# An identity matrix made on the chip, and convolution weights loaded without their zeros

**Profiler page.** The page is one execution under the profiler, slowest core; times in us unless marked ns, Lnnn a source line. Parts: engine busy times, 40 slices in busy tenths (PEclk is TensorE's granted clock), DMA queues, the critical chain, the costliest instruction groups (busy, mean ns, idle before and its releaser), DMA issues.

```text
span 92.1 us, 1811 instructions; the slowest of 8 cores (90.4 to 92.1 us)
## 1 busy us (share of the span) xinstructions
PE 83.3 (90%) x724; PEld 69.8 (76%) x724; DVE 59.3 (64%) x122; ACT 45.6 (50%) x88; POOL 12.1 (13%) x22
## 2 busy tenths in 40 slices
PE   5998599999989999999999999999999999997600
PEld 5996455989889899899998958767687798695300
DVE  0006524759998999999989989792639006445930
ACT  4106444765899878979975499000000417234200
POOL 7200000004000000000000000298970000000000
PEclk9999999999999999999999999999999999999985
DMA  2999999999999999999820000000000000020071
GB/s 23 275 196 272 297 236 221 331 400 384 307 319 354 325 322 345 350 315 372 302 78 14 0 0 0 0 0 7 0 0 0 0 0 0 0 80 34 6 276 67
DMA packets 5584, 14.99 MB, mean 163 GB/s; under 512 B 788, under 2 KB 1688, under 8 KB 5576
## 3 DMA queue, kind: packets, MB, share of 16 engines
q1 hardware_dynamic: 5432, 14.73, 50.5%
q10 hardware_dynamic: 144, 0.15, 0.5%
HBM read 13.83 MB, written 1.05 MB: 161 GB/s over the span
## 4 chain that ended last, share of the span: by engine, by line
issue 39%; PE 15%; SPq 13%; DMA 13%; POOL 9%; DVE 4%; ACT 1%; DVEq 1%; POOLq 0%; ACTq 0%
DMA pc<-packC 13%; PE ps L911 4%; SPq L278 4%; POOL mixed L338 3%; POOL mixed L340 3%; SPq L293 2%; POOL mixed L342 2%; PE ps L932 2%; SPq L284 2%; SPq L288 1%; SPq L297 1%; PE ps L890 1%; POOL agg L345 1%; PE ps L892 1%; PE ps L891 1%
## 5 line engine op out<-in xcount | busy, mean ns | idle before, releaser
L837 PE MATMUL ps<-xsH,wL 128*128 128x256 f32 x88 | 23.4, 289 | 0.2 <-DVE wL L524 0.2
L838 PE MATMUL ps<-xsH,wH 128*128 128x256 f32 x88 | 22.3, 277 | 0.0
L837 PEld LDWEIGHTS ps<-xsH,wL 128*128 128x128 f32 x88 | 16.5, 188 | 1.4 <-DVE wL L524 0.5
L843 PE MATMUL ps<-xsL,wH 128*128 128x256 f32 x88 | 17.3, 278 | 0.0
L838 PEld LDWEIGHTS ps<-xsH,wH 128*128 128x128 f32 x88 | 16.6, 188 | 0.0
L843 PEld LDWEIGHTS ps<-xsL,wH 128*128 128x128 f32 x88 | 13.3, 188 | 0.0
L524 DVE TENSOR_TENSOR wL<-wraw,wH 128x1024 fp32r<-128x1024 f32 x9 | 11.0, 1220 | 0.6 <-ACT wH L391 0.6
L391 ACT ACTIVATE wH<-wraw 128x1024 fp32r<-128x1024 f32 x10 | 10.5, 1052 | 0.0
L429 ACT ACTIVATE flT<-ps 128x512 f32<-128x512 f32 (+1 forms) x5 | 2.5, 509 | 16.0 <-PE ps L911 16.0
L404 ACT ACTIVATE hr<-ps 128x256 f32<-128x256 f32 x22 | 7.9, 379 | 4.7 <-PE ps L843 4.4
L539 DVE TENSOR_TENSOR hr<-hr,ps 128x256 f32<-128x256 f32 x22 | 8.4, 416 | 0.5 <-ACT hr L404 0.3
(11 more groups left out here) (149 smaller groups left out, 135.2 us busy)
## 6 DMA issues: line engine op xcount, KB each, us to landing
wraw<-w SPq DMA_DIRECT2D x10, 512.0 KB, 12.1
w2raw<-w SPq DMA_DIRECT2D x7, 512.0 KB, 19.3
x<-x SPq DMA_DIRECT2D x4, 264.0 KB, 6.2
xn<-xn SPq DMA_DIRECT2D x2, 512.0 KB, 19.6
out<-fl SPq DMA_DIRECT2D x3, 256.0 KB, 2.1
pc<-packC SPq DMA_DIRECT2D x1, 596.0 KB, 12.2
wraw<-w SPq DMA_DIRECT2D x2, 256.0 KB, 8.4
ebn<-eb SPq DMA_DIRECT2D x1, 512.0 KB, 19.8
```

The costliest lines, as they stand in the source:

```text
L837: pe.matmul(to, lo, xsH[:, f], start=(f == 0 and m == 0 and not last), stop=False, skip_group_check=True)
L838: pe.matmul(to, hi, xsH[:, f], start=False, stop=False, skip_group_check=True)
L843: ins = pe.matmul(to, wH[:, i % WRING, at:at + P], xsL[:, f], start=False, stop=(last and f == FT - 1), skip_group_check=True)
```

**Old kernel.**

- median of 3 runs: 94.11 us (93.51 to 95.9)
- profiled execution, its own time: 93.92 us
- its span, slowest core (all cores): 92.1 us (90.4 to 92.1)
- granted TensorE clock, by core: 0.978 to 0.992
- PE busy: 83.3 us (90%)
- DVE busy: 59.3 us (64%)
- ACT busy: 45.6 us (50%)
- POOL (GpSimd) busy: 12.1 us (13%)
- moved by DMA: 14.99 MB

**Computes.**

```python
def _L0_cond_ref(x, c, weight, c_weight, bias):      # weight (64, 16, 9), 4 groups
    out = lax.conv_general_dilated(x, weight, (1,), [(4, 4)], feature_group_count=4, ...)
    return out + (c @ c_weight.T)[:, :, None] + bias[None, :, None]

def _qlora_linear(x, wq, A, B):
    return x @ jnp.tile(wq, (1, 4)).T + 0.5 * x @ A.T @ B.T

gate, up = silu(_qlora_linear(y, w1q, a1, b1)), _qlora_linear(y, w3q, a3, b3)
x = x + _qlora_linear(gate * up, w2q, a2, b2)         # y = _L0_cond_ref(x, ...), L 1024, hidden 2752

att = softmax(gelu(gelu(c @ W0 + b0) @ W1 + b1) @ W2 + b2)      # 8 kernels
flat = einsum(att-mixed 64x64 weight, x) + att @ bias_k         # per sample
scores = softmax(flat @ router_weight.T + router_bias)          # 64 experts
w_dense = the 8 largest scores of each row, zeros elsewhere
x = x + flat * w_dense.sum(-1) + w_dense @ expert_bias
```

**Patch.** GpSimd makes the 128x128 identity from `ones` with an `affine_select`, and `ident` is no longer a part of `packB`. The convolution's weights are loaded as `own_taps`, 160 columns instead of 320, right behind the first quarter of x; GpSimd multiplies them twice by a column of 0 and 1 (`group`) into the even and odd groups of `pairs`. The matrix `both` moves from `packB` to a ninth slot of `ashT`.

```diff
-FB, NB = fields([("condT", NS), ("cwT2", 2 * CH), ("cbias2", 2), ("both", YC), ("ident", P)])
+FB, NB = fields([("condT", NS), ("cwT2", 2 * CH), ("cbias2", 2), ("group", 2)])
...
+        own_taps = sb("own_taps", [P, STEPS, PHASE, GCH])
         pairs = sb("pairs", [P, STEPS, CH])
+        ident = sb("ident", [P, P])
...
             for q in range(FOLD):
                 sp.dma_start(x8[:, q], x8_d[:, q]).then_inc(in_x[q], 16)
-            sp.dma_start(pairs[:], pairs_d).then_inc(in_pairs, 16)
+                if q == 0:
+                    sp.dma_start(own_taps[:], pairs_d).then_inc(in_pairs, 16)
             sp.dma_start(ashT[:], ash_d).then_inc(in_ash, 16)
...
             pool.memset(warm[:], 0.0).then_inc(warm_ok, 1)
+            pool.wait_ge(ones_ok, 1)
+            pool.affine_select(ident[:], ones[:], [[1, P]], ALU.is_equal, 0.0, base=0, channel_multiplier=-1).then_inc(ident_ok, 1)
             pool.memset(y2[:, :, :, :, TAPS - 1:], 0.0).then_inc(zero_y, 1)
             pool.memset(braw[:], 0.0).then_inc(zero_lora, 1)
             pool.memset(agg[:], 0.0).then_inc(zero_agg, 1)
             pool.memset(remB[:].bitcast(F32), 0.0).then_inc(zero_rem, 1)
 
+            pool.wait_ge(in_pairs, 16)
+            pool.wait_ge(in_b, 16)
+            for g in range(2):
+                pool.tensor_scalar(pairs[:].rearrange("p j (t g c) -> p (j t) g c", t=PHASE, g=2)[:, :, g],
+                                   own_taps[:].rearrange("p j t c -> p (j t) c"), B("group")[:, g:g + 1], None, ALU.mult).then_inc(pairs_ok, 1)
             pool.wait_ge(in_a2, 16)
...
             def turn_x(q):
                 pe.wait_ge(in_x[q], 16)
                 for n in range(NS):
-                    ins = pe.transpose(ps[:, xT_bank(q), n * P:(n + 1) * P], x8[:, q, n, PAD // PHASE:PAD // PHASE + P], B("ident"))
+                    ins = pe.transpose(ps[:, xT_bank(q), n * P:(n + 1) * P], x8[:, q, n, PAD // PHASE:PAD // PHASE + P], ident[:])
...
             def conv():
 
-                pe.wait_ge(in_pairs, 16)
+                pe.wait_ge(pairs_ok, 2)
                 pe.wait_ge(folded, 3)
...
-                    ins = pe.matmul(ps[:, 7, p * CH:p * CH + YC], yst[:, columns(p)], B("both"), start=True, stop=True)
+                    ins = pe.matmul(ps[:, 7, p * CH:p * CH + YC], yst[:, columns(p)], ashT[:, LT, :], start=True, stop=True)
...
             context()
+            pe.wait_ge(ident_ok, 1)
             for q in range(FOLD):
                 turn_x(q)
```

More of the change, by code:

```diff
@@ L160, in build @@
         wT = sb("wT", [P, PAIRS, P], F32R)
-        xT, ashT, ebn, w2t, ebL = over([("xT", [P, FOLD, PHASE * TOK], F32), ("ashT", [P, LT, YC], F32)],
+        xT, ashT, ebn, w2t, ebL = over([("xT", [P, FOLD, PHASE * TOK], F32), ("ashT", [P, LT + 1, YC], F32)],
                                        [("ebn", [P, L], F32), ("w2t", [P, L], F32R)], [("ebL", [P, L], F32R)])
@@ L181, in build @@
         stored = sem("stored")
-        warm_ok, ones_ok, zero_y, zero_agg, zero_rem, zero_lora = (
-            sem(n) for n in ("warm_ok", "ones_ok", "zero_y", "zero_agg", "zero_rem", "zero_lora"))
+        warm_ok, ones_ok, ident_ok, pairs_ok, zero_y, zero_agg, zero_rem, zero_lora = (
+            sem(n) for n in ("warm_ok", "ones_ok", "ident_ok", "pairs_ok", "zero_y", "zero_agg", "zero_rem", "zero_lora"))
         mlp_ps, mlp_ok, att_ps, attl_ok, att_max, att_exp, att_rs, att_ok, attB_ps, attB_ok, mixed_ok, agg_ok = (
@@ L617, in _ @@
             dve.wait_ge(in_ash, 16)
-            dve.tensor_reduce(partA[:], ashT[:, :, PAD:YC:TAPS].rearrange("p t r -> p r t"), AX.X, ALU.add).then_inc(partA_ok, 1)
+            dve.tensor_reduce(partA[:], ashT[:, 0:LT, PAD:YC:TAPS].rearrange("p t r -> p r t"), AX.X, ALU.add).then_inc(partA_ok, 1)
             conv_out()
@@ L780, in turn_conv @@
                     for n in range(PAIRS):
-                        ins = pe.matmul(to[:, h, n], cs[:, h, n, :], B("ident").rearrange("p (k t w) -> p k t w", k=2, t=PHASE),
+                        ins = pe.matmul(to[:, h, n], cs[:, h, n, :], ident[:].rearrange("p (k t w) -> p k t w", k=2, t=PHASE),
                                         start=True, stop=True, is_transpose=True, skip_group_check=True)
@@ L815, in turn_z @@
                 for p in range(PAIRS):
-                    ins = pe.transpose(ps[:, 7, columns(p)], zrep[:, p].rearrange("p a r -> p (a r)"), B("ident"))
+                    ins = pe.transpose(ps[:, 7, columns(p)], zrep[:, p].rearrange("p a r -> p (a r)"), ident[:])
                 ins.then_inc(zT_ps, 1)
@@ L918, in turn_back @@
                 for t in range(LT // ND):
-                    ins = pe.matmul(ps[:, flat_bank(p, d), t * P:(t + 1) * P], flT[:, p, d * LT // ND + t, :], B("ident"),
+                    ins = pe.matmul(ps[:, flat_bank(p, d), t * P:(t + 1) * P], flT[:, p, d * LT // ND + t, :], ident[:],
                                     start=(t == 0), stop=False, is_transpose=True, skip_group_check=True)
@@ L925, in score_bias @@
                 pe.wait_ge(score0_ok, p + 1)
-                pe.matmul(ps[:, router_bank(p), EXP:2 * EXP], B("ident"), score0[:, p], start=True, stop=False)
+                pe.matmul(ps[:, router_bank(p), EXP:2 * EXP], ident[:], score0[:, p], start=True, stop=False)
             def scores(n, own=slice(None)):
@@ L952, in turn_weights @@
                 pe.wait_ge(kept_ok, p + 1)
-                pe.transpose(ps[:, router_bank(p), P:2 * P], kept[:, p].bitcast(F32).rearrange("p a e -> p (a e)"), B("ident")).then_inc(wT_ps, 1)
+                pe.transpose(ps[:, router_bank(p), P:2 * P], kept[:, p].bitcast(F32).rearrange("p a e -> p (a e)"), ident[:]).then_inc(wT_ps, 1)
             def bias_mix(p, d):
@@ L1129, in shared_inputs @@
         taps[k % 2 * CH:(k % 2 + 1) * CH, k // 2] = dense[:, k]
-    pairs = np.zeros((2, 2, PHASE, GCH, STEPS, PHASE, 2, GCH), zero)
+    pairs = np.zeros((2, 2, PHASE, GCH, STEPS, PHASE, GCH), zero)
     for h in range(2):
@@ L1138, in shared_inputs @@
                         if 0 <= k < TAPS:
-                            pairs[h, g, s, :, j, t, g, :] = a["L0_cond_weight"][o:o + GCH, :, k].T
+                            pairs[h, g, s, :, j, t, :] = a["L0_cond_weight"][o:o + GCH, :, k].T
     ash = np.zeros((LR, TAPS, L), zero)
@@ L1166, in shared_inputs @@
     packB = {"cwT2": a["L0_cond_c_weight"][by_half].transpose(2, 0, 1), "cbias2": np.tile(a["fside_S_0"][by_half].T, (2, 1)),
-             "both": both, "ident": np.eye(P, dtype=zero)}
+             "group": np.stack([r // HC % 2 == g for g in range(2)], axis=1).astype(zero)}
     ashT = ash.reshape(YC, FOLD, P, PHASE).transpose(2, 1, 3, 0).reshape(P, LT, YC)
+    ashT = np.concatenate([ashT, both[:, None]], axis=1)
     packC = {"sel": np.tile(np.eye(QD, dtype=zero), (NQD, 1)), "stack": np.tile(np.eye(EXP, dtype=zero), (P // EXP, 1)),
@@ L1171, in shared_inputs @@
              "rwT": a["L1_ffn_router_weight"].T.reshape(LT, P, EXP).transpose(1, 0, 2), "mix": mix}
-    shared = {"packA": pack(FA, NA, packA), "pairs": pairs.reshape(P, STEPS, CH), "packM": pack(FM, NM, packM), "packC": pack(FC, NC, packC), "pick": pick, "ash": ashT, "w": w, "lora": lora_b, "a2": a2, "w2": w2,
+    shared = {"packA": pack(FA, NA, packA), "pairs": pairs.reshape(P, STEPS, PHASE, GCH), "packM": pack(FM, NM, packM), "packC": pack(FC, NC, packC), "pick": pick, "ash": ashT, "w": w, "lora": lora_b, "a2": a2, "w2": w2,
               "eb": np.tile(a["L1_ffn_expert_bias"], (2, 1))}
@@ L1182 @@
     shared, packB = shared_inputs(a)
-    shapes = {"packA": (P, NA), "packB": (P, NB), "pairs": (P, STEPS, CH), "packM": (P, NM), "packC": (P, NC), "pick": (NS, PAIRS, P), "x8": (P, FOLD, NS, XB), "xn": (PAIRS, P, L), "ash": (P, LT, YC),
+    shapes = {"packA": (P, NA), "packB": (P, NB), "pairs": (P, STEPS, PHASE, GCH), "packM": (P, NM), "packC": (P, NC), "pick": (NS, PAIRS, P), "x8": (P, FOLD, NS, XB), "xn": (PAIRS, P, L), "ash": (P, LT + 1, YC),
               "w": (UP, P, WC), "lora": (NQD, TERMS * LR, LB, P), "a2": (P, UNITS, RANK), "w2": (FULL + 2, P, L), "eb": (P, L)}
```

**Predicted.** TensorE was taken to bound the kernel, almost never idle from the convolution onward. Starting the convolution at 10.45 instead of 10.85 us gains 0.4 us: 94.11 - 0.4 gives 93.7 us, range 93.0 to 94.5 us.

**Effect.** Slower: a run takes 2.9% more time than it did.

The changed kernel takes 96.42 us (median of 4 executions, 95.84 to 96.84), the kernel before 94.40 us (median of 4, 93.51 to 95.90). The ratio is 1.0294, 95% interval 1.0253 to 1.0336: slower by 2.9%, where 93.7 us was forecast.

The account below looks back on a forecast made before the run.

Parts of the forecast that it names:

- TensorE bounds the kernel, and what moves the convolution's start moves the end: From the convolution onward TensorE is almost never idle, so the change is worth what it moves the start at 10.85 us.
- Pairs is ready by 9.3 us, ahead of the fold: Before the convolution: taps land near 7 us, GpSimd's two spread operations take at most 2.2 us, so pairs no longer delays it.
- The last quarter of x lands where it did, since packB gives back the bytes that the taps take: Loads of x: 80 KB of taps go ahead of the second quarter, about 82 KB leave packB; no delay expected.
- The convolution starts at 10.45 us: Start of the convolution: about 10.45 us instead of 10.85, a gain of 0.4 us.
- The gain from pairs: At the convolution's start: no longer waiting for the 160 KB load of pairs was to gain 0.4 us.
- The chain behind moves along unchanged: Everything after the convolution's start shifts earlier with it, unchanged, so the 0.4 us gain reaches the end.
- The weights come no later, as the queue has 144 KB less: Loads of the weights after the early loads: no delay, with 144 KB less in the queue.
- The strongest way to slower, late taps and a late spread (94.9 us): Before the convolution: taps land at 9.4 us, spread takes 2.2, start at 11.65, 0.8 us late; no separate chance given.

**Why the prediction was wrong.**

The forecast was 93.7 us, a gain of 0.4 us; measured was 96.42 us, a loss of 2.0 us against the median of the kernel before, or a ratio of 1.029. The main cause of the measured time: in each of the four measured executions one core or more was over 1.3 us above the median of the eight, and the one that was traced had TensorE's clock at half rate during the convolution, 4.08 us for the 40 matmuls instead of 2.39. The time is that of the slowest core, so one such core is enough. With 12 matmuls on zeros ("warm" matmuls) more in the idle time ahead of the convolution the ratio to the kernel before went from 1.015 (1.0065 to 1.0231) to 1.0045 (0.9990 to 1.0100) on one chip. With all tiles of the layers put back at their old addresses, the same 12 matmuls took it from 1.019 (1.0105 to 1.0283) to 0.999 (0.9948 to 1.0032). Whether the change is what brought this event on is another question, and the counts below say that much of it was chance.

The slowest core of the changed kernel's profile (94.9 us) against that of the kernel before (92.1 us) gives the account up to the second layer, 58.04 against 55.30 us:

| | |
|---|---|
| convolution starts later, 11.55 against 10.85 us | +0.70 us |
| convolution takes longer, 4.08 against 2.39 us | +1.69 us |
| the rest, inside the first layer | +0.35 us |
| sum | +2.74 us |

Point by point:

- **TensorE bounds the kernel, and what moves the convolution's start moves the end.** Right: the whole difference is there when the second layer starts, and the rest takes as long as before.
- **Pairs is ready by 9.3 us, ahead of the fold.** Right, with room: the taps landed 3.0 us after their issue, not near 7 us, and both spread operations took 1.35 us, where 2.2 us was the bound; pairs was complete at 5.7 us on the slowest core, and by 6.9 us on every core. The identity took 0.29 us, off the path.
- **The last quarter of x lands where it did, since packB gives back the bytes that the taps take.** This step failed first. The fold's last addition starts at 10.29 us instead of 9.68 (mean of the cores), 0.6 us later. Equal bytes did not mean equal arrival: the 82 KB left ScalarE's queue, whose load landed 3.5 us after its issue before and 3.3 us after it in the changed kernel, and the 80 KB entered SyncE's queue ahead of three of the quarters. On another chip, kernels with the whole pairs behind x gave 9.76 and 9.91 us, and kernels with the taps ahead of x 10.00 and 9.97 us, one execution each. So the direction is the same, but the size there is only 0.1 to 0.2 us; why it was 0.6 us in the first comparison was not explained.
- **The convolution starts at 10.45 us.** It started at 11.14 us on average, where the kernel before has 10.67. The gain from pairs was sized too high as well. In the changed kernel the convolution starts 0.85 us after the start of the last addition on every core, not 0.71, so with x unmoved the slowest core's would by estimate have started at 9.72 + 0.85 = 10.57 us, a gain of 0.28 us and not 0.4; and in the kernel before only three of eight cores waited for pairs longer than that, so on average 0.14 us was gained. More than that was lost to x.
- **The chain behind moves along unchanged.** This step failed twice, and it holds the larger sum. It took the durations of rows as fixed while the idle time in front of them changed; the clock is not fixed. And it took the first layer as untouched, since no instruction of it is changed; but each of its tiles had moved by 480 or 640 bytes, and four units, 56 matmuls, took 6.24 instead of 6.10 us on every core, three times in a row: with the shorter last stretch (5.73 against 5.66 us) 0.49 us, a bit under a fifth of the 2.74 us. The kernel before with nothing but unused space added shows the slower step on all cores (0.70 against 0.68 us for six matmuls), and the changed kernel with the old addresses the 6.10 us on all cores. Four cores of the kernel before had the slower step too, at 26 to 31 us and with the old addresses, so something else that is not known can bring it as well.
- **The weights come no later, as the queue has 144 KB less.** SyncE's queue has only 80 - 18 = 62 KB less, as the 82 KB of `packB` went through ScalarE's. It did no harm: no part of the loss is a wait for weights.
- **The strongest way to slower, late taps and a late spread (94.9 us).** It did not happen: the taps were the first to be there. The right rival was their cost to what stands behind them in the queue.

The Trainium skill, "SBUF — State Buffer", Specifications, gives 16-byte cachelines for a partition. By that alone a shift of 480 or 640 bytes, both multiples of 16, would leave the first layer as it was. The traces have 6.24 us in place of 6.10, so more than the place within such a line matters. Which tile is responsible was not tried: `xsH`, `xsL`, `zT` and `BT` went from multiples of 64 bytes to 32 beyond one, `wL` and `wH` stayed on multiples of 64. The second layer's tiles went 32 bytes off as well and its stage took as long as before (14.7 us), so the distance to a multiple of 64 is not the whole rule.

What stays open is whether the clock falls more often because of the change. Single cores some 2 us behind the others, with the same mean clock of 0.96 to 0.97, are in the executions of the kernel before too. On the two chips on which it ran again, 31 of its 54 executions had a core over 1.3 us above the median of the eight; of the changed kernel and the one with the old addresses, without the added warm matmuls, 13 of 22 had one. These counts show no difference. With the 12 warm matmuls 4 of 33 had one: the matmuls make the event rare, and don't abolish it. Idle time is part of what brings it on but not the whole: six cores with 1.5 to 1.9 us of it ahead of the convolution fell, eight with as much did not. A fall cost 1.7 us on five of these six cores (4.03 to 4.08 us for the convolution) and 1.2 us on the sixth. So that it struck all four executions of the first comparison is in part chance, and the ratio of 1.029 is likely more than the change costs. On the chip on which the changed kernel ran again, the ratio was 1.015, and the medians over all executions were 95.08 us before and 95.45 us after the change. Sure for every execution is the smaller part, 1.0 us on the typical core of the first comparison (92.2 against 91.2 us on the chip just named): 0.4 us by the later start, about 0.5 us by addresses.

**What to carry to other kernels.**

A load that is put early in a queue can delay what stands behind it (here by 0.1 to 0.6 us for 80 KB), and bytes saved in another queue didn't pay it back; ask first which tile is waited for last, and put nothing ahead of it. Where TensorE waits for loads, the price is not only the wait: in more than half of all executions without added warm matmuls, 57 of 101, some core was over 1.3 us behind the median of the eight, and the slowest core is the time. Where such a core was traced with its convolution at half the clock, idle time stood ahead of it. A dozen warm matmuls in that gap left the typical core where it was (92.2 us) and made such executions rare (4 of 33). So before a change of a few tenths is judged, look at all cores of several executions of both kernels. And when a tile is added or resized, look at the addresses of all behind it, and compare the step of unchanged matmuls before and after.

**What was not expected of the hardware.**

- The same 56 matmuls take 6.10 or 6.24 us (2.3%) at a granted clock of 1.00, as the addresses of tiles in SBUF are the old or the moved ones; eight cores in each of six traces agree within 0.02 us.
- At a granted clock of 0.81, which one chip had in the later part of the first layer in all four kernels traced there, six of these matmuls take 0.80 us at either placing, so that a lower clock hides this cost.
- TensorE's clock fell to 0.50 on six of the 18 cores that started the convolution at 11.35 us or later, and on none of the 62 that started earlier. Of the nine that had 12 more warm matmuls ahead of it none fell. In one execution two cores that started within 0.1 us of the fallen one kept 1.00.
